# Softmax normalization in an attention stage: reciprocals taken once per pair of heads, the broadcast and the multiply moved some chunks later

### What does this kernel compute?

```python
scores = jnp.einsum('bhqd,bhkd->bhqk', q, k) * scale
causal = jnp.tril(jnp.ones((s, s), dtype=bool))
scores = jnp.where(causal, scores, jnp.asarray(-1000000000.0, scores.dtype))
attn = jax.nn.softmax(scores, axis=-1)
out = jnp.einsum('bhqk,bhkd->bhqd', attn, v)
out = out.transpose(0, 2, 1, 3).reshape(b, s, H * D)
return out @ Wo.T
```

### What was edited?

The head's output is first copied out of PSUM without normalization (evace). The sums of a head go to row 0, 32 or 64 of one PSUM buffer, by head number modulo 3, in place of row 0 of two alternating buffers. The two reciprocals of a pair are taken one after the other behind the odd head's last chunk. The broadcast matmul of the even head is issued by TensorE ahead of the tail 4 chunks after that head's last, that of the odd head 7 chunks after; it writes a PSUM buffer of its own. VectorE multiplies the copied output by it, in place, from PSUM, at the same chunks; the copy of the broadcast to SBUF is gone. The first chunk of a head now waits for the copy of the head two before it, and for the reciprocal of the head three before it.

```diff
+            pending_rb = []
+
+            def flush_rb(j):
+                while pending_rb and pending_rb[0][1] <= j:
+                    hh, _ = pending_rb.pop(0)
+                    b.wtm(te, f"{pp}ii:recip:{hh}")
+                    if hh == 0:
+                        b.wtm(te, f"{pp}i:B")
+                    else:
+                        b.wtm(te, f"{pp}ii:norm:{hh - 1}")
+                    r0 = 32 * (hh % 3)
+                    b.inc(te.matmul(out=b.pb[5][:], lhsT=b.onesf[r0:r0 + 1, :],
+                                    rhs=b.recb[r0:r0 + 1, :],
+                                    start=True, stop=True), b.s_mm)
+                    b.mark(f"{pp}ii:mmrb:{hh}", b.s_mm)
+
             def emit_tail(j):
                 h, kc = chunks[j]
                 h2 = h // 4
+                flush_rb(j)
...
                 if kc == 0:
                     if h >= 2:
-                        b.wtm(te, f"{pp}ii:norm:{h - 2}")
-                        b.wtm(te, f"{pp}ii:recip:{h - 2}")
+                        b.wtm(te, f"{pp}ii:evace:{h - 2}")
+                    if h >= 3:
+                        b.wtm(te, f"{pp}ii:recip:{h - 3}")
...
-                ins = te.matmul(out=b.pb[4 + h % 2][0:1, :], lhsT=b.onesb[:, 0:1],
+                ins = te.matmul(out=b.pb[4][32 * (h % 3):32 * (h % 3) + 1, :],
+                                lhsT=b.onesb[:, 0:1],
                                 rhs=b.probs[:, 512 * (j % 4):512 * (j % 4 + 1)],
                                 start=(kc == 0), stop=(kc == NC - 1))
...
                 if kc == NC - 1:
-                    b.wtm(te, f"{pp}ii:recip:{h}")
-                    sl = slot_ctr2[0] % 2
-                    slot_ctr2[0] += 1
-                    slot_of_rb[h] = sl
-                    if prev_user[sl] is not None:
-                        b.wtm(te, prev_user[sl])
-                    prev_user[sl] = f"{pp}ii:recb:{h}"
-                    b.inc(te.matmul(out=b.pb[SB[sl]][:], lhsT=b.onesf[0:1, :],
-                                    rhs=b.recb[0:1, :], start=True, stop=True), b.s_mm)
-                    b.mark(f"{pp}ii:mmrb:{h}", b.s_mm)
+                    pending_rb.append((h, j + 4 + 3 * (h % 2)))
...
+            flush_rb(10 ** 9)
...
+            pend_norm = []
+
+            def flush_norm(j):
+                while pend_norm and pend_norm[0][1] <= j:
+                    hh, _ = pend_norm.pop(0)
+                    b.wtm(v, f"{pp}ii:mmrb:{hh}")
+                    v.tensor_tensor(out=AP(a1t, 512 * hh, [[16384, 128], [1, 512]]),
+                                    in0=AP(a1t, 512 * hh, [[16384, 128], [1, 512]]),
+                                    in1=b.pb[5][:], op=ALU.mult)
+                    b.mark(f"{pp}ii:norm:{hh}", b.s_dv)
+
             for j, (h, kc) in enumerate(chunks):
...
                 if kc == NC - 1:
                     b.wtm(v, f"{pp}ii:mmsu:{j}")
-                    v.reciprocal(out=b.recb[0:1, :], in_=b.pb[4 + h % 2][0:1, :])
-                    b.mark(f"{pp}ii:recip:{h}", b.s_dv)
-                    b.wtm(v, f"{pp}ii:mmrb:{h}")
-                    v.tensor_copy(out=b.recb[:], in_=b.pb[SB[slot_of_rb[h]]][:])
-                    b.mark(f"{pp}ii:recb:{h}", b.s_dv)
-                    v.tensor_tensor(out=AP(a1t, 512 * h, [[16384, 128], [1, 512]]),
-                                    in0=b.pb[2 + h % 2][:], in1=b.recb[:],
-                                    op=ALU.mult)
-                    b.mark(f"{pp}ii:norm:{h}", b.s_dv)
+                    v.tensor_copy(out=AP(a1t, 512 * h, [[16384, 128], [1, 512]]),
+                                  in_=b.pb[2 + h % 2][:])
+                    b.mark(f"{pp}ii:evace:{h}", b.s_dv)
+                    if h % 2 == 1:
+                        for hh in (h - 1, h):
+                            v.reciprocal(out=b.recb[32 * (hh % 3):32 * (hh % 3) + 1, :],
+                                         in_=b.pb[4][32 * (hh % 3):32 * (hh % 3) + 1, :])
+                            b.mark(f"{pp}ii:recip:{hh}", b.s_dv)
+                    pend_norm.append((h, j + 4 + 3 * (h % 2)))
+                flush_norm(j)
+            flush_norm(10 ** 9)
```

More of the change, by code:

```diff
@@ L759, in emit_tail @@
                     if h >= 2:
-                        b.wtm(te, f"{pp}ii:norm:{h - 2}")
-                        b.wtm(te, f"{pp}ii:recip:{h - 2}")
+                        b.wtm(te, f"{pp}ii:evace:{h - 2}")
+                    if h >= 3:
+                        b.wtm(te, f"{pp}ii:recip:{h - 3}")
                     if h == 0:
                         b.wtm(te, f"{pp}i:qn:31")
-                    if h == 1:
-                        b.wtm(te, f"{pp}i:B")
                 te.matmul(out=b.pb[2 + h % 2][:],
```

### What did one profiled run look like?

The page is one execution under the profiler, slowest core; times in us unless marked ns, Lnnn a source line. Parts: engine busy times, 40 slices in busy tenths (PEclk is TensorE's granted clock), DMA queues, the critical chain, the costliest instruction groups (busy, mean ns, idle before and its releaser), DMA issues.

```text
span 4132.4 us, 36922 instructions; the slowest of 8 cores (4106.2 to 4132.4 us)
## 1 busy us (share of the span) xinstructions
PE 2701.3 (65%) x9902; PEld 941.3 (23%) x9902; DVE 1115.1 (27%) x1796; ACT 955.0 (23%) x1599; POOL 904.6 (22%) x1707
## 2 busy tenths in 40 slices
PE   1445618866666688708880688587787788807882
PEld 0112103321111133303330233121122133303331
DVE  4342630024454410131003101333333310031003
ACT  2121110013333311131110000454455421130110
POOL 1122004430000034404440344000000034403441
PEclk9777759976766789959995899688788789958996
DMA  9995059850000069947784988000000059846874
GB/s 199 189 200 80 6 144 132 122 81 1 0 1 1 0 91 123 118 106 99 109 114 151 184 123 120 1 1 1 1 1 1 1 73 123 122 103 96 112 105 114
DMA packets 399892, 345.59 MB, mean 84 GB/s; under 512 B 173520, under 2 KB 388688, under 8 KB 389200
## 3 DMA queue, kind: packets, MB, share of 16 engines
q0 software_dynamic: 255344, 223.54, 40.4%
q1 hardware_dynamic: 141328, 97.66, 9.8%
q10 hardware_dynamic: 3024, 22.02, 1.8%
HBM read 516.20 MB, written 16.78 MB: 129 GB/s over the span
## 4 chain that ended last, share of the span: by engine, by line
PE 47%; DMA 19%; DVE 17%; issue 10%; POOL 3%; ACT 2%; SPq 1%; DVEq 1%; ACTq 0%; POOLq 0%
PE pb L692 9%; PE pb L868 8%; PE pb L770 6%; DVE recb L53 6%; PE pb L744 6%; DVE a L53 6%; PE pb L766 5%; PE pb L1193 5%; DMA wbuf<-wkv_t 5%; DMA wbuf<-wb_t 4%; DMA a<-x 3%; PE pb L783 3%; DVE sm L53 2%; DMA a<-a 2%; PE pb L363 2%
## 5 line engine op out<-in xcount | busy, mean ns | idle before, releaser
L53 ACT ACTIVATE probs<-pb,bvec 128x512 bf16<-128x512 f32 x768 | 527.8, 687 | 668.8 <-PE pb L744 595.4
L53 DVE CAST a<-pb 128x512 bf16<-128x512 f32 x208 | 143.9, 692 | 1654.1 <-PE pb L1224 516.1
L852 POOL DMA_DIRECT2D wbuf<-wo_t x256 | 135.3, 530 | 1535.9 <-PE pb L868 1473.2
L53 ACT ACTIVATE x<-a 128x512 bf16<-128x512 bf16 (+1 forms) x224 | 181.9, 812 | 1094.9 <-DVE sm L53 542.1
L692 PE MATMUL pb<-a,wbuf 128*128 128x512 bf16 x1024 | 265.8, 418 | 230.6 <-DMA a<-a 176.6
L766 PE MATMUL pb<-probs,V 128*128 128x512 bf16 x768 | 325.3, 424 | 91.0 <-DVE probs L53 90.9
L1193 PE MATMUL pb<-wbuf,a 128*128 128x512 bf16 x1376 | 344.7, 400 | 25.6 <-DMA wbuf<-wb_t 24.9
L53 DVE TENSOR_TENSOR probs<-probs,masks 128x512 bf16<-128x512 bf16 x512 | 217.7, 425 | 475.3 <-ACT probs L53 464.7
L744 PE MATMUL pb<-a,KT 128*128 128x512 bf16 x768 | 333.9, 435 | 3.7 <-ACT probs L53 3.7
L770 PE MATMUL pb<-probs,onesb 128*1 128x512 bf16 x768 | 317.7, 414 | 0.0
L868 PE MATMUL pb<-wbuf,a 128*128 128x512 bf16 x1024 | 266.7, 419 | 57.2 <-DVE a L53 52.7
(11 more groups left out here) (94 smaller groups left out, 2181.1 us busy)
## 6 DMA issues: line engine op xcount, KB each, us to landing
a<-x SPq DMA_DIRECT2D x43, 1024.0 KB, 7.4
wbuf<-wb_t POOLq DMA_DIRECT2D x344, 128.0 KB, 3.9
wbuf<-wq_t POOLq DMA_DIRECT2D x256, 128.0 KB, 4.2
wsmall<-wq_t POOLq DMA_DIRECT2D x256, 128.0 KB, 4.3
wbuf<-wo_t POOLq DMA_DIRECT2D x256, 128.0 KB, 4.4
wsmall<-wo_t POOLq DMA_DIRECT2D x256, 128.0 KB, 4.5
a<-x ACTq DMA_DIRECT2D x21, 1024.0 KB, 8.3
probs<-wb_t POOLq DMA_DIRECT2D x168, 128.0 KB, 3.9
```

What stands on the lines that cost most here:

```text
L53: ins = f(*a, **k)
L852: b.inc(g.dma_start(out=b.wchunk_buf(idx, 8), in_=b.wo_h[128 * hc:128 * (hc + 1), 512 * og:512 * (og + 1)]), sem, 16)
```

### What were the times without the change?

| what | value |
|---|---|
| time, two runs | 4108.0 and 4154.0 us, median 4131.0 us |
| the profiled execution | time 4134.0 us, span 4132.4 us (core 0) |
| granted TensorE clock, mean of core 0 | 0.796 |
| PE busy | 2701.3 us (65% of the span) |
| VectorE busy | 1115.1 us (27%) |
| ScalarE busy | 955.0 us (23%) |
| chain that ended last, by engine | PE 47%, DMA 19%, DVE 17%, issue 10% |
| reciprocals (1x512) | 64, mean 3346 ns, 214.1 us in all |
| broadcast matmuls (L783) | 128, mean 1092 ns, 126.9 us in all |

### Faster or slower?

Run time went down by 3.0%.

The changed kernel took 4014.2 us (median of 11 runs, 3999.4 to 4262.3) beside 4153.2 us for the kernel before (median of 10, 4107.0 to 4364.2). The ratio is 0.9701, 95% interval 0.9659 to 0.9743: 3.0% faster. (Both medians hold some runs in which one die ran slower; the ratio leaves them out.) On the 4131.0 us before, the ratio stands for 4007 us; the forecast was 3975, with a range of 3920 to 4045. The profiled execution took 4003.1 us, with a span of 4001.5 us on core 2.

The account below looks back on a forecast made before the run. TensorE was taken to set the pace in stage ii, standing still at each head's end. Savings of 128 us (pass 1) and 35 (pass 0), 163 off 4131, less a few us for longer tails, gave 3975 us, range 3920 to 4045.

Parts of the forecast that it names:

- Pass 1: 128 us forecast: Stage ii, pass 1: excess per pair of heads falls from 17 to 9 us, saving 8 us, 128 us over 16 pairs.
- The excess of a pair over its 32 chunks: Pass 1 before the change: a pair takes 44.3 us, its 32 chunks at 0.85 us only 27.2, the other 17 excess.
- The excess left: Pass 1 after the change: 9 us a pair remain from waits, two broadcasts and 1 us for the clock.
- waits 4.5: Pass 1 after the change: about 1.5 us for the even head's copy and mask, 3 us for the even reciprocal.
- broadcasts 3.5: Pass 1 after the change: a pair's two broadcasts stay on TensorE, 1.5 to 2 us each.
- The clock term: Pass 1 after the change: the slower clock was allowed 1 us a pair.
- Pass 0: 35 us forecast: Stage ii, pass 0: masks queue behind both reciprocals; about 2 us saved a pair, 35 us over 16 pairs.
- the stop before the change: Pass 0 before the change: TensorE's standing at each head's end, counted as 2 x 8.2 us a pair.
- 1.5 + 8.4 + 3.6 + 0.7: Pass 0 after, us a pair: even head's stop, masks behind both reciprocals, moved broadcasts, masks behind late multiplies (perhaps 0.7).
- The stage's end: At each stage's end: a longer tail takes a few us off the saving.
- the broadcasts' cost to TensorE: Pass 0 after the change: the moved broadcasts take back 3.6 us of the 6.5 us saved a pair.
- The rival: Both passes: low clock from reciprocal waits, and late multiplies holding pass 0 masks, lose 3 us a pair; about 4230 us; slower 0.03.

### Why was the prediction right, and which of its terms were off?

**The main cause was named rightly.** The kernel became 3.0% faster (ratio 0.9701, 0.9659 to 0.9743) because TensorE no longer stands still twice per pair of heads for a whole chain of reciprocal, broadcast, copy and multiply. VectorE's work is the same (1114.9 us busy after, 1115.1 before). With the new buffers and the early copy out kept, but each head's chain put back at its own end, the kernel ran as before: ratio 0.9991, attention stage 522.5 and 714.5 us in the two passes (522.1 and 713.6 before). So the gain is all in when the chain runs: in pass 1 TensorE's waits fell from 158.0 to 83.1 us, 74.9 of the 95.8 us that the stage got shorter. It has two halves that partly replace each other: pairing the reciprocals without delaying broadcast and multiply took the stage to 476.1 and 668.5 us, the delay without pairing to 507.0 and 623.9, both together to 498.9 and 617.8.

**Pass 1: 128 us forecast, 95.8 measured.** The mechanism was right: short masks at the even head's end, a wait of the next odd head's first chunk for the even reciprocal, the second reciprocal hidden behind chunks that need no mask. The sizes were off by 2 us a pair, in both ends of the subtraction:

- The excess of a pair over its 32 chunks was put at 17 us before the change, with chunks of 0.85 us. With a fourth row of sums and later broadcasts, so that TensorE waits for no reciprocal until the stage's end, the stage less waits and broadcasts took 450.2 us, 28.1 a pair or 0.88 a chunk (among the chunks with a mask every third step is 0.95 and not 0.85). The excess was 713.6/16 - 28.1 = 16.5 us.
- The excess left was put at 9 us; it was 617.8/16 - 28.1 = 10.5. Its terms, forecast and measured: waits 4.5 and 5.2 (83.1/16; the wait for the reciprocal was 3.3 and not 3, and the end of the stage is in it); broadcasts 3.5 and 3.2; the slower clock 1 and 2.1 (484.1 - 450.2 = 33.9 us over 16 pairs).

The clock term was thus both named and too small by half, the largest miss of this sum. The fourth row and the later broadcasts took 3.1 us of waiting out of a pair and saved 6.05, and the granted clock of the stage rose from 0.89 to 0.98: a wait of TensorE here costs nearly twice its length, the rest being matmuls at half rate behind it. The Trainium skill, TensorE: Matmul & The Clock Gate, section "HAM oscillation — how this bites in real kernels", tells of a kernel in which a long wait before each burst of matmuls sends the engine back to half rate, so that each next burst starts slow and pays again. This trace agrees that every pair pays again, with the 0.89 and 0.98 just given, but here the burst starts at full rate: the clock fell 1.5 us behind the end of the wait (2717.91, half rate from about 2719.4).

**Pass 0: 35 us forecast, 23.2 measured.** That masks queue behind both reciprocals was right: the wait is 8.34 us, and with plain copies in place of the reciprocals it is 3.00 us and the stage is 60.5 us shorter. The same page of the Trainium skill, section "Architectural detail: the array is 16× 32×32, not 1× 128×128", calls VectorE's queue a strict FIFO; the trace agrees, with masks that start at 1225.04, 0.1 us behind the second reciprocal. The term that was off most is the stop before the change: the sum took 2 x 8.2 us a pair, though the rows it read give 7.8 a stop, and TensorE's waits and broadcasts in the kernel before came to 15.5 a pair. After the change they came to 13.7, where 1.5 + 8.4 + 3.6 + 0.7 = 14.2 was forecast. So the stops shrank by 1.7 us a pair and not by 2.2, and 0.3 of that went to chunk matmuls that took longer (274.9 us before, 279.0 after), for which the sum had nothing. The stage's end, within these figures, grew from 7.6 to 11.8 us (last sum to first projection matmul, read in pass 1), where the forecast had "a few us" in all. Both passes fell short of the forecast, so neither miss hid the other.

**What the forecast did not see.** It took the broadcasts' cost to TensorE (3.6 us a pair) as the price of the delay in pass 0, but the price is another. With broadcast and multiply right behind the reciprocals, pass 0 took 476.1 us, 22.8 less than with the delay, although waits and broadcasts add up to the same (218.6 us without the delay, 219.9 with it). The difference is in the chunks' own matmuls (257.5 and 279.0 us), and it is a matter of how many of them run at half rate. On one core with complete records (core 7) 147 of the 768 did so without the delay, 222 with it; in one pair there the half rate went on for 4.9 us behind the stop without the delay (1227.6 to 1232.5) and for 8.9 us with it (1187.8 to 1196.7). The cores of the changed kernel bear this out: their stage times in pass 0 go up with that count, from 492.7 us at 202 such matmuls to 511.0 us at 286, 0.22 us each. Why the half rate lasts longer with the delay was not isolated.

**The rival** had every pair lose 3 us through the low clock and late multiplies, for 4230 us. Both effects are there (2.1 us a pair in pass 1, 0.9 us or less in pass 0), but they are smaller than the standing that was taken away.

### What carries over to other kernels?

When a chain that bounces between two in-order engines stops the busy one, count the stops and not the work: here equal VectorE work gave 1.0, 0.98, 0.97 or 0.95 of the time by its place alone (the last with one more row for the sums). Whether a step should be moved out of a stop depends on the loop around it: where chunks that don't need VectorE could fill the time, delaying broadcast and multiply gained 51 us (pass 1); where every chunk needs VectorE, keeping them in the stop was 23 us better (pass 0). One rule for both passes was not the best for either. And price a wait of TensorE by the matmuls behind it too: 3.1 us less waiting a pair was worth 6.05.

### What did the runs show of the hardware that was not expected?

- The half rate can come after the wait. Behind the wait for the reciprocal in pass 1 the first matmuls ran at full rate (0.38 us at 2717.91; granted clock 1.00 until 2719.0), and only from about 2719.4 on at half rate (0.58 to 0.63 us, granted clock 0.50, its level of 1.2 GHz), until about 2726. The same behind the 3.00 us wait in the run with copies for reciprocals: full rate at 1223.95 and 1224.26, half rate at 1224.57. It is not so each time: in one pair of pass 0 of the changed kernel (core 7) the clock fell 0.3 us after TensorE stopped for its 8.34 us (at 1179.5, with a wait of 1.22 us shortly before), so the fall comes at no fixed time of a stop.
- With no wait over 1.5 us in the loop, TensorE held the full level (granted clock 0.99 to 1.00 on all eight cores, 2620 to 3080 us of the run without waits for reciprocals).
- The price of a reciprocal: 3350 ns for one row of 512 sums, where a copy of the same row took 0.73 us (two in 1.47 us in the run with copies). The Trainium skill, VectorE: DVE Perf Modes, section "First, the fixed hardware budget", has reciprocal as an iterative divide with a repeat count of 8 and gives no time for it; here it takes 4.6 times as long as the copy.
